# A fused encoder stack on one core: the first tile's last norm computed with features on partitions, and new instruction orders on every engine

## The chip, the cores and the metric

The kernel runs on one NeuronCore of one Trainium2 chip, as a single launch. The metric is the device time of that core in microseconds (us). TensorE is called PE here (its weight loads PEld), VectorE DVE, ScalarE ACT, GpSimd POOL, and SyncE SP; each has its own instruction queue, worked through in order, and they meet only at semaphores.

## The reference, cut to what matters

The input is 64 clips of 375 samples and two channels; each clip gives 4 patches of 128 samples, so there are 256 tokens of 128 features. They pass through five blocks; all of them after the first add to the running value `h`:

```python
h = tok(x, W, b, gamma, beta)                    # patch projection, token norm
h = h + proxy_attention(layernorm(h), proxy)     # 16 proxies, causal within a clip
h = h + product_key_experts(layernorm(h), ...)   # 8 heads, two top-16 of 64 keys, top-16 of the pairs
h = h + clip_attention(layernorm(h), ...)        # below
h = h + gated_experts(layernorm(h), ...)         # 8 experts, the best 2 weighted

def clip_attention(x):
    embs = relu(x @ We1.T + be1) @ We2.T + be2
    kq = relu(x @ Wk1.T + bk1) @ Wk2.T + bk2
    K, Q = kq[..., :128], kq[..., 128:]
    return softmax(Q @ K.T) @ embs               # over the 4 tokens of one clip

def gated_experts(x):
    logits = x @ gate_w + gate_b                 # top 2, softmax over the two
    return sum_e weight_e * (relu(x @ w1_e + b1_e) @ w2_e + b2_e)
```

`layernorm` subtracts the mean over the 128 features and divides by the root of the variance plus 1e-5. All data are float32.

## The kernel before, in words

The 256 tokens are two tiles of 128 tokens, t = 0 and t = 1. Every step is a small function that issues one or a few instructions on one engine and names the semaphores it waits for. Behind the functions of an engine stands a list of calls, written out by hand, that is the order of its queue; nothing else decides the order. Tile 0 runs ahead of tile 1, and DVE works almost without a break through the top-k of tile 0 and then of tile 1: `first_keys` (MAX, the best 8 of 64), `strike_keys` (a MATCH_VALUE_LOAD and a MATCH_REPLACE, which strike those 8), `last_keys` (MAX, the next 8), and the same on the 54 candidate pairs (`first_pairs`, `strike_pairs`, `last_pairs`, `drop_pairs`). POOL builds the pairs and the weights (`build_pairs`, `shift_pairs`, `divide`, `pair_weights`), PE sums the weights of the heads into `chain[t]` (`sum_heads`), DVE multiplies by the gelu (`expert_mix`, tile `expert_t`), and PE adds the expert rows (`expert_up`).

Tile 0 then takes this way. Its third norm is already computed with features on partitions: `expert_up_t` leaves the centred value, turned, in `residual_bank[:, 0:128]`; ACT squares it (`square_h2`), PE multiplies by a matrix of 1/128 so that every row holds the variances of the tokens (`var_rows`), ACT takes Ln and Exp(-0.5 x) (`log_var_rows`, `inverse_std_rows`), and DVE multiplies (`scale_h2_t`) into `xt[:, 0, 0]`. With it PE runs `mlp_hidden`, `keys`, `queries`, `values` and `clip_logits`; DVE takes the maximum (`clip_max`), ACT the exponential (`clip_softmax`, which also gives the sum `total`), PE turns it (`turn_clip`), ACT copies it (`keep_clip_t`), and PE forms `residual_clip` + `clip_output` in `residual_bank[:, 256:384]`, tokens on partitions, not yet divided by `total`.

The last norm of tile 0 is then taken with tokens on partitions: `h_stats(0, 4)`, `variance(0, 4)` on DVE, `log_var(0, 4)`, `inverse_std(0, 4)` on ACT (with 1e-5 times `total` squared as epsilon, from `scale_clip_eps`), `normalize(0, 4)` on DVE, `turn_x(0, 3)` on PE, `keep_xt(0, 3)` on ACT into `xt[:, 0, 1]`. From there come `gate_logits(0)` and the hidden units of the eight experts. `stay_warm(n)` issues n matmuls of 256 columns in bfloat16 on a constant tile `busy`, whose results nobody reads.

Behind `gate_logits(0)` PE's list mixes the experts of tile 0 with the unfinished part of tile 1: `sum_halves(1)`, `sum_heads(1, 2)` and `expert_up(1)` finish its expert rows, `turn_x(1, 2)` turns its third norm, and `mlp_hidden(1, ...)` begins its clip attention. The experts of tile 1 stand last, and DVE adds each expert's share to the output.

## Time and profile before

| | us |
|---|---|
| median of 3 runs | 68.73 (68.24 to 68.96) |
| the profiled execution, whole | 68.47 |
| its span, first to last instruction | 66.5 |
| PE / DVE / ACT / POOL busy in the span | 61.5 / 46.7 / 36.3 / 28.7 |

The span is what the profiler saw on the core; the profiled execution as a whole took 1.97 us more, which lies ahead of the first instruction and behind the last. Instruction and interval times below are from that one execution. A matmul of float32 shows as two MATMUL records (x2). An instruction's record can overlap the next one's on the same engine, so the distance between two starts is what an instruction costs its queue, and its length is what somebody waiting for its result has to wait.

### The profile page before, as it was taken

How to read it: one execution, taken by the hardware profiler on the slowest of the kernel's cores; microseconds unless marked ns; L12 is line 12 of the kernel's file. 1: busy time of each engine (PE TensorE's matmuls, PEld its weight loads, DVE VectorE, ACT ScalarE, POOL GpSimd, SP SyncE). 2: the span in 40 equal slices, each digit the busy share in tenths (PEclk: the TensorE clock that was granted, in tenths of full speed). 3: DMA queues.
4: the chain of work that ended last, by engine and by line, in shares of the span. 5: the costliest groups of instructions: out<-in, count | busy, mean ns of one | idle time of the engine just before them, and what ended most of it. 6: DMA issues, size and time to landing. Idle time of an engine off the chain costs nothing.

```text
span 66.5 us, 1608 instructions
## 1 busy us (share of the span) xinstructions
PE 61.5 (93%) x461; PEld 52.6 (79%) x461; DVE 46.7 (70%) x333; ACT 36.3 (55%) x122; POOL 28.7 (43%) x76
## 2 busy tenths in 40 slices
PE   2999899999998999999999988999999999999940
PEld 2697777988875786577999767899998898999930
DVE  2007869999999999999999978375305096843570
ACT  0704867499999511014454833198672863798300
POOL 6100224520457775207567896027990000099600
PEclk9999999999999999999999999999999999999999
DMA  0979999999700000000000000000000000010001
GB/s 0 271 245 321 356 392 425 411 424 419 281 15 0 0 5 0 0 5 0 15 0 0 0 0 0 0 0 0 15 0 0 0 0 0 0 39 0 0 0 39
DMA packets 2026, 6.11 MB, mean 92 GB/s; under 512 B 225, under 2 KB 1122, under 8 KB 1634
## 3 DMA queue, kind: packets, MB, share of 16 engines
q1 hardware_dynamic: 1730, 5.62, 22.5%
q10 hardware_dynamic: 288, 0.40, 1.8%
q8 instruction: 3, 0.05, 0.3%
q14 instruction: 5, 0.04, 0.2%
HBM read 5.89 MB, written 0.13 MB: 91 GB/s over the span
## 4 chain that ended last, share of the span: by engine, by line
PE 75%; ACT 10%; DVE 9%; issue 2%; ACTq 0%; DVEq 0%
PE wide L786 12%; PE wide L805 8%; PE wide L506 8%; PE wide L704 4%; PE chain L642 4%; PE wide L715 4%; PE wide L617 3%; PE chain L506 3%; PE wide L545 3%; PE wide L734 3%; DVE acc L1572 2%; PE wide L692 2%; ACT L1061 2%; ACT L1059 2%; ACT scores L1050 2%
## 5 line engine op out<-in xcount | busy, mean ns | idle before, releaser
L506 PE MATMUL wide<-busy 128*128 128x256 bf16 x63 | 10.0, 301 | 1.2 <-DVE busy L1272 1.2
L786 PE MATMUL wide<-xt,w 128*128 128x128 f32 x64 | 9.6, 281 | 0.0
L1169 ACT ACTIVATE hid<-wide,later 128x128 f32<-128x128 f32 x32 | 9.3, 366 | 0.6 <-PE wide L786 0.5
L304 POOL TENSOR_TENSOR pairs<-best 128x32 f32<-128x32 f32 (+3 forms) x20 | 4.6, 263 | 9.5 <-DVE best L1392 9.5
L506 PEld LDWEIGHTS wide<-busy 128*128 128x128 bf16 x63 | 6.6, 110 | 2.6 <-DVE busy L1272 1.2
L786 PEld LDWEIGHTS wide<-xt,w 128*128 128x128 f32 x64 | 8.2, 193 | 0.3 <-issue 0.2
L805 PE MATMUL wide<-w,hid 128*128 128x128 f32 x56 | 8.1, 276 | 0.0
L435 POOL TENSOR_TENSOR b_weighed<-b,gate_w 128x1024 f32<-128x1024 f32 x2 | 3.8, 1896 | 9.3 <-DVE gate_w L1557 8.2
L1572 DVE SCALAR_TENSOR_TENSOR acc<-wide,gate_w,acc 128x128 f32<-128x128 f32 x12 | 4.2, 349 | 5.1 <-PE wide L805 4.8
L805 PEld LDWEIGHTS wide<-w,hid 128*128 128x128 f32 x56 | 7.2, 193 | 0.1
L1386 DVE MATCH_REPLACE8 rest<-best,scores 128x64 f32<-128x64 f32 x32 | 6.4, 208 | 0.0
L1392 DVE MAX8 best<-rest 128x8 f32<-128x64 f32 x32 | 5.4, 211 | 0.0
L1381 DVE MAX8 best<-scores 128x8 f32<-128x64 f32 x32 | 5.4, 211 | 0.0
L506 PE MATMUL chain<-busy 128*128 128x256 bf16 x41 | 5.3, 272 | 0.0
L506 PEld LDWEIGHTS chain<-busy 128*128 128x128 bf16 x41 | 4.0, 100 | 1.2 <-issue 0.6
L617 PE MATMUL wide<-keymat,z_t 128*128 128x256 f32 (+1 forms) x20 | 4.8, 355 | 0.0
L961 ACT ACTIVATE lnvar<-mv,eps 128x1 f32<-128x1 f32 x7 | 2.0, 289 | 3.9 <-DVE mv L1288 3.8
L1084 ACT ACTIVATE top_exp<-top_shift,kappa 128x32 f32<-128x32 f32 (+1 forms) x6 | 2.0, 328 | 3.2 <-POOL top_shift L332 3.1
L1050 ACT ACTIVATE scores<-wide 128x256 f32<-128x256 f32 (+1 forms) x10 | 3.0, 342 | 1.0 <-PE wide L617 1.0
L1300 DVE BATCH_NORM_STATS2 stats<-chain 128x6 f32<-128x128 f32 x2 | 0.6, 294 | 4.0 <-PE chain L522 4.0
L617 PEld LDWEIGHTS wide<-keymat,z_t 128*128 128x128 f32 x20 | 2.9, 190 | 0.6 <-issue 0.2
L704 PE MATMUL wide<-xt,mlpw 128*128 128x128 f32 x24 | 3.3, 279 | 0.0
(203 smaller groups left out, 148.6 us busy)
## 6 DMA issues: line engine op xcount, KB each, us to landing
w<-w_dram SPq DMA_DIRECT2D x2, 1024.0 KB, 11.4
mlpw<-mlpw_dram SPq DMA_DIRECT2D x1, 1280.0 KB, 9.2
keyw<-keyw_dram SPq DMA_DIRECT2D x2, 512.0 KB, 6.6
b<-b_dram SPq DMA_DIRECT2D x1, 512.0 KB, 12.7
const<-const_dram ACTq DMA_DIRECT2D x1, 264.5 KB, 3.0
later<-later_dram SPq DMA_DIRECT2D x1, 176.0 KB, 7.1
patches<-patches_dram ACTq DMA_DIRECT2D x1, 128.0 KB, 2.8
tok_w<-tok_w_dram SPq DMA_DIRECT2D x1, 128.0 KB, 2.7
```

What stands on the lines that cost most here:

```text
L304: pool.tensor_tensor(pairs[:, t, hs, at:at + ni * nj].rearrange("p h (i j) -> p h i j", j=nj), best[:, t, hs, 0, i0:i0 + ni].unsqueeze(3). ...
L506: nc.tensor.matmul(bank[:, 0:256], busy[:, 0:128], busy[:, :], start=True, stop=True)
L617: nc.tensor.matmul(score_bank[t][q][:, 0:(h1 - h0) * 2 * KEYS], z_t[:, t, :], keymat[:, h0:h1, :, :].rearrange("f h a k -> f (h a k)"), st ...
L704: last = nc.tensor.matmul(mlp_bank[t][i][:, c * 128:(c + 1) * 128], (wk1_t, we1_t)[i // 2][:, u * 128:(u + 1) * 128], xt[:, t, 0, :], star ...
L786: last = nc.tensor.matmul(hid_bank[n % len(hid_bank)][:, f * 128:(f + 1) * 128], w1[:, e, f, :], xt[:, t, 1, :], start=True, stop=True)
L805: last = nc.tensor.matmul(to[:, 0:D], hid[:, t, e, f, :], w2[:, e, f, :], start=(f == 0), stop=(f == FCH - 1))
L1050: nc.scalar.activation(scores[:, t, h0:h1, :, :].rearrange("p h a k -> p (h a k)"), score_bank[t][q][:, 0:(h1 - h0) * 2 * KEYS], ACT.Copy) ...
L1169: last = nc.scalar.activation(hid[:, t, e, f, :], hid_bank[n % len(hid_bank)][:, f * 128:(f + 1) * 128], ACT.Relu, bias=b1[:, unit:unit + 1])
L1381: nc.vector.max(best[:, t, hd, a, 0:8], scores[:, t, hd, a, :]).then_inc(best8, 1)
L1386: nc.vector.match_replace(rest[:, t, hd, a, :], best[:, t, hd, a, 0:8], scores[:, t, hd, a, :], REMOVED).then_inc(rest_ready, 1)
L1392: nc.vector.max(best[:, t, hd, a, 8:16], rest[:, t, hd, a, :]).then_inc(best16, 1)
L1572: nc.vector.scalar_tensor_tensor(acc[:, t, e + 1, :], expert_bank[t][e][:, 0:D], gate_w[:, t, e:e + 1], before, ALU.mult, ALU.add)\
```

## The change

For tile 0 the last norm is computed with features on partitions. Both terms of the clip attention's output are centred over the features in advance: `sum_bias` (ACT) and `mean_rows(0)` (POOL) give the mean of each row of `h_bias`, `centre_bias` (ACT) subtracts it; `keep_embs(0)` now also sums its rows, `mean_rows(1)` and `centre_embs` do the same for `embs`. PE forms the turned, centred output in `chain[1][:, 256:384]` (`residual_clip_t`, `clip_output_t`), beside the one with tokens on partitions, which is kept for the residual. ACT squares it (`square_h3`), PE adds the rows of the variances to the epsilon (`var3_rows` on top of `eps_rows`, from `square_clip_diag`), ACT takes Ln and Exp, and DVE multiplies (`scale_h3_t`) into `xt[:, 0, 1]`. Gone are, for tile 0, `h_stats`, `variance`, `log_var`, `inverse_std`, `normalize`, `turn_x`, `keep_xt` of the last norm and `scale_clip_eps`. `keep_h3` no longer waits for `normalize` but for `clip_out`, and `sum_halves(1)` waits for `scale_h3_t`, since both use `chain[1]`.

The lists of calls of all four engines are rewritten. The core of the diff:

```diff
+            def mean_rows(i):
+                pool.wait_ge((bias_sum_ready, embs_ready)[i], 1)
+                pool.tensor_scalar(row_mean[:, i:i + 1], centring[:, i:i + 1], -1.0 / D, 1.0,
+                                   ALU.mult, ALU.mult).then_inc(row_mean_ready, 1)
...
             def sum_halves(t):
                 pe.wait_ge(halves_ready, 1)
+                pe.wait_ge(xt_ready[0], 2)
...
+            def residual_clip_t():
+                pe.wait_ge(clip_diag_ready, 1)
+                pe.wait_ge(centred_ready, 1)
+                nc.tensor.matmul(chain[1][:, 256:384], bias_centred[:, :], clip_diag[:, :], start=True, stop=False)
+            def clip_output_t():
+                pe.wait_ge(clip_t_ready, 1)
+                pe.wait_ge(centred_ready, 2)
+                nc.tensor.matmul(chain[1][:, 256:384], embs_centred[:, :], clip_t[:, 0, :],
+                                 start=False, stop=True).then_inc(residual_t_done, 1)
+            def eps_rows():
+                pe.wait_ge(clip_eps_ready, 1)
+                pe.wait_ge(query_ready, 1)
+                pe.wait_ge(consts_set, 1)
+                nc.tensor.matmul(var_bank[:, 128:256], ones[:, :], clip_eps_diag[:, :], start=True, stop=False)
+            def var3_rows():
+                pe.wait_ge(squared_ready, 2)
+                nc.tensor.matmul(var_bank[:, 128:256], mean_ones[:, :], h3_squared[:, :],
+                                 start=False, stop=True).then_inc(var_rows_done, 1)
...
+            def sum_bias():
+                act.wait_ge(h_bias_ready, 1)
+                nc.scalar.activation(bias_copy[:, :], h_bias[:, 0, :], ACT.Copy, accum_out=centring[:, 0:1])\
+                    .then_inc(bias_sum_ready, 1)
+            def centre_bias():
+                act.wait_ge(row_mean_ready, 1)
+                nc.scalar.activation(bias_centred[:, :], h_bias[:, 0, :], ACT.Identity, bias=row_mean[:, 0:1])\
+                    .then_inc(centred_ready, 1)
+            def centre_embs():
+                act.wait_ge(row_mean_ready, 2)
+                act.wait_ge(embs_ready, 1)
+                nc.scalar.activation(embs_centred[:, :], embs[:, 0, :], ACT.Identity, bias=row_mean[:, 1:2])\
+                    .then_inc(centred_ready, 1)
+            def square_clip_diag():
+                act.wait_ge(clip_diag_ready, 1)
+                nc.scalar.activation(clip_eps_diag[:, :], clip_diag[:, :], ACT.Square, scale=math.sqrt(LN_EPS))\
+                    .then_inc(clip_eps_ready, 1)
+            def square_h3():
+                act.wait_ge(residual_t_done, 2)
+                nc.scalar.activation(h3_squared[:, :], chain[1][:, 256:384], ACT.Square)\
+                    .then_inc(squared_ready, 1)
...
             def keep_h3():
+                act.wait_ge(clip_out, 1)
                 act.wait_ge(clip_inv, 1)
-                act.wait_ge(xn_ready[0], 1)
...
+            def scale_h3_t():
+                dve.wait_ge(rstd_rows_ready, 2)
+                nc.vector.tensor_tensor(xt[:, 0, 1, :], chain[1][:, 256:384], rstd3_rows[:, :], ALU.mult)\
+                    .then_inc(xt_ready[0], 1)
...
-            h_stats(0, 4)
-            variance(0, 4)
-            normalize(0, 4)
+            scale_h3_t()
```

DVE in the top-k of tile 0, ahead of the shares of heads 4 and 5 (the first SCALAR_TENSOR_TENSOR `share`); `rest` and `best` from `scores` are by now the keys of tile 1. Before:

```order
L1386 MATCH_REPLACE rest<-best,scores 128x64
L1408 MAX pair_top<-left8 128x8
L1381 MAX best<-scores 128x8 x2
L1386 MATCH_REPLACE rest<-best,scores 128x64 x2
L1437 RECIPROCAL inv16<-norm16 128x2
L1413 MATCH_REPLACE left16<-pair_top,left8 128x54
L1392 MAX best<-rest 128x8 x2
L1430 TENSOR_REDUCE norm16<-top_exp 128x2
L1386 MATCH_REPLACE rest<-best,scores 128x64
L1437 RECIPROCAL inv16<-norm16 128x2
L1422 SCALAR_TENSOR_TENSOR share<-left16,weight 128x108
L1413 MATCH_REPLACE left16<-pair_top,left8 128x54 x2
```

and now:

```order
L1460 MAX best<-scores 128x8
L1492 MATCH_REPLACE left16<-pair_top,left8 128x54 x3
L1509 TENSOR_REDUCE norm16<-top_exp 128x2
L1460 MAX best<-scores 128x8
L1509 TENSOR_REDUCE norm16<-top_exp 128x2
L1516 RECIPROCAL inv16<-norm16 128x2
L1492 MATCH_REPLACE left16<-pair_top,left8 128x54
L1516 RECIPROCAL inv16<-norm16 128x2
L1460 MAX best<-scores 128x8 x3
L1501 SCALAR_TENSOR_TENSOR share<-left16,weight 128x108
L1460 MAX best<-scores 128x8 x2
L1501 SCALAR_TENSOR_TENSOR share<-left16,weight 128x108
```

Between the sums and the shares, four strikes of keys of tile 1 (MATCH_REPLACE `rest`) stood ahead of the first share and now none does; they are issued later.

PE from the end of tile 0's third norm to its clip logits; `L692`/`L705` is a bias matmul, `L704`/`L717` is `mlp_hidden`, `L715`/`L728` are `keys` and `queries` (4 each), `L734`/`L747` is `values`. Before:

```order
L742 MATMUL wide2<-later,const 128x128
L692 MATMUL chain0<-later,const 128x256
L704 MATMUL chain0<-xt,mlpw 128x128 x2
L704 MATMUL wide4<-xt,mlpw 128x128 x2
L704 MATMUL wide5<-xt,mlpw 128x128 x4
L715 MATMUL wide4<-hk,mlpw 128x128 x4
L715 MATMUL wide1<-hk,mlpw 128x128 x4
L734 MATMUL wide5<-mlpw,he 128x128 x4
L749 MATMUL wide2<-kq 128x128
```

and now:

```order
L755 MATMUL wide2<-later,const 128x128
L518 MATMUL wide0<-busy 128x256 x8
L717 MATMUL wide5<-xt,mlpw 128x128 x4
L717 MATMUL wide4<-xt,mlpw 128x128 x2
L717 MATMUL chain0<-xt,mlpw 128x128 x2
L747 MATMUL wide5<-mlpw,he 128x128 x4
L728 MATMUL wide4<-hk,mlpw 128x128 x4
L728 MATMUL wide1<-hk,mlpw 128x128 x4
L518 MATMUL wide0<-busy 128x256 x4
L762 MATMUL wide2<-kq 128x128
```

`values` moved from behind `queries` to ahead of `keys`, and `mlp_hidden` begins with the four units that `values` needs.

ACT from the exponential of the clip logits (`clip_p`) to the turned input of the gate. Before:

```order
L1149 ACTIVATE clip_p,total<-wide2,negmax 128x128
L1074 ACTIVATE expo<-shifted,kappa 128x216
L1142 ACTIVATE embs<-wide5 128x128
L1155 ACTIVATE clip_t<-chain0 128x128
L1084 ACTIVATE top_exp<-top_shift,kappa 128x32
L961 ACTIVATE lnvar<-mv,clip_eps 128x1
L1084 ACTIVATE top_exp<-top_shift,kappa 128x32
L967 ACTIVATE rstd<-lnvar 128x1
L1031 ACTIVATE xt<-chain0 128x128
```

and now:

```order
L1230 ACTIVATE clip_p,total<-wide2,negmax 128x128
L1109 ACTIVATE expo<-shifted,kappa 128x216
L1236 ACTIVATE clip_t<-chain0 128x128
L1161 ACTIVATE embs_centred<-embs,row_mean 128x128
L1119 ACTIVATE top_exp<-top_shift,kappa 128x32
L1167 ACTIVATE clip_eps_diag<-clip_diag 128x128
L1173 ACTIVATE h3_squared<-chain1 128x128
L1119 ACTIVATE top_exp<-top_shift,kappa 128x32
L1179 ACTIVATE ln_var3_rows<-wide1 128x128
L1184 ACTIVATE rstd3_rows<-ln_var3_rows 128x128
```

Three pieces of the new norm (`h3_squared`, `ln_var3_rows`, `rstd3_rows`) and two of its inputs (`embs_centred`, `clip_eps_diag`) stand where `lnvar`, `rstd` and the copy `xt` stood; the copy of `embs` is gone from here, since it now stands ahead of `kq`.

PE over the same stretch, from `turn_clip` to `gate_logits`. Before:

```order
L754 MATMUL chain0<-const,clip_p 128x128
L506 MATMUL wide0<-busy 128x256 x4
L769 MATMUL wide3<-h_bias,clip_diag 128x128
L761 MATMUL wide3<-embs,clip_t 128x128
L506 MATMUL wide0<-busy 128x256 x13
L552 MATMUL chain0<-const,xn 128x128
L506 MATMUL wide0<-busy 128x256 x4
L775 MATMUL chain0<-later,xt 128x8
```

and now:

```order
L767 MATMUL chain0<-const,clip_p 128x128
L518 MATMUL wide0<-busy 128x256 x3
L781 MATMUL chain1<-clip_diag,bias_centred 128x128
L787 MATMUL chain1<-clip_t,embs_centred 128x128
L808 MATMUL wide3<-h_bias,clip_diag 128x128
L774 MATMUL wide3<-embs,clip_t 128x128
L795 MATMUL wide1<-clip_eps_diag,ones 128x128
L800 MATMUL wide1<-h3_squared,mean_ones 128x128
L518 MATMUL wide0<-busy 128x256 x8
L814 MATMUL chain0<-later,xt 128x8
```

Four matmuls of 128 columns came in, the transpose went, and of 21 fillers in this stretch 11 are left.

## Rows read from the trace of the kernel before

**Rows 1.** The page, part 1: busy us (share of the span) xinstructions.

```profile
PE 61.5 (93%) x461; PEld 52.6 (79%) x461; DVE 46.7 (70%) x333; ACT 36.3 (55%) x122; POOL 28.7 (43%) x76
```

**Rows 2.** The chain that ended last, last pieces: start, length, what.

```profile
40.84 0.32 PE chain L775 x2
...
61.62 0.45 PE chain L805 x4
```

**Rows 3.** Timeline of PE: start, length, engine, line, tiles [idle before <-releaser].

```profile
28.53 0.49 PE L662 MATMUL wide<-expert_t,up_centred 128*128 128x128 f32 x2
...
29.38 0.49 PE L669 MATMUL wide<-h_squared,mean_ones 128*128 128x128 f32 x2
...
31.26 0.60 PE L704 MATMUL chain<-xt,mlpw 128*128 128x128 f32 x4
...
34.83 1.06 PE L734 MATMUL wide<-mlpw,he 128*128 128x128 f32 x8
35.72 0.39 PE L749 MATMUL wide<-kq 128*128 128x128 f32 x2
...
37.81 0.39 PE L761 MATMUL wide<-embs,clip_t 128*128 128x128 f32 x2
...
40.77 0.39 PE L775 MATMUL chain<-later,xt 128*128 128x8 f32 x2
...
42.98 0.39 PE L684 MATMUL chain<-rows,expert_t 128*128 128x128 f32 x2
...
45.94 0.71 PE L704 MATMUL wide<-xt,mlpw 128*128 128x128 f32 x4
```

**Rows 4.** Timeline of ACT, 29 to 39 us.

```profile
29.05 0.28 ACT L1095 ACTIVATE h_squared<-wide 128x128 f32<-128x128 f32 x1 [3.22 <-PE wide L662]
29.91 0.37 ACT L1101 ACTIVATE ln_var_rows<-wide,eps 128x128 f32<-128x128 f32 x1 [0.58 <-PE wide L669]
...
30.33 0.31 ACT L1107 ACTIVATE rstd_rows<-ln_var_rows 128x128 f32<-128x128 f32 x1
...
35.03 0.37 ACT L1137 ACTIVATE kq<-wide,later 128x128 f32<-128x128 f32 x1 [0.53 <-PE wide L715]
...
36.47 0.37 ACT L1149 ACTIVATE clip_p<-wide,negmax 128x128 f32<-128x128 f32 x1 [0.27 <-DVE negmax L1493]
...
37.35 0.28 ACT L1155 ACTIVATE clip_t<-chain 128x128 f32<-128x128 f32 x1
```

**Rows 5.** Groups of ACT by line and form: busy us, mean ns.

```profile
L975 ACT ACTIVATE rstd_diag<-const,rstd 128x128 f32<-128x128 f32 x2 | 0.8, 395 | 0.0
```

**Rows 6.** Timeline of DVE, 12 to 36 us.

```profile
12.82 0.61 DVE L1381 MAX8 best<-scores 128x8 f32<-128x64 f32 x4
13.35 0.07 DVE L1386 MATCH_VALUE_LOAD rest<-best,scores 128x8 f32 x1
...
14.12 0.34 DVE L1381 MAX8 best<-scores 128x8 f32<-128x64 f32 x2
...
27.13 0.26 DVE L1422 SCALAR_TENSOR_TENSOR share<-left,weight 128x108 f32<-128x108 f32 x1
...
28.20 0.27 DVE L1445 TENSOR_TENSOR expert_t<-chain,gelu_t 54x128 f32<-54x128 f32 x1
...
30.69 0.27 DVE L1464 TENSOR_TENSOR xt<-wide,rstd_rows 128x128 f32<-128x128 f32 x1
...
35.73 0.08 DVE L1413 MATCH_VALUE_LOAD left<-pair_top,left 128x8 f32 x1
...
36.15 0.29 DVE L1493 TENSOR_REDUCE negmax<-wide 128x1 f32<-128x128 f32 x1 [0.16 <-PE wide L749]
```

**Rows 7.** Busy time by stretch: us, PE, PEld, DVE, ACT, POOL (x), PEclk, DMA share, GB/s.

```profile
20.00:28.00 8.00, 7.64 (x55) 5.41 (x53) 8.00 (x79) 3.16 (x11) 5.01 (x14) 1.00 0.00 1
28.00:36.00 8.00, 8.00 (x66) 7.20 (x66) 7.99 (x71) 3.23 (x10) 4.00 (x14) 1.00 0.02 4
```

**Rows 8.** Timeline of POOL, 24 to 25 us.

```profile
24.64 0.64 POOL L352 TENSOR_TENSOR share<-taken,weight 128x216 f32<-128x216 f32 x1
```

357 lines of the change are left out of this document (185 added, 172 removed).

## Prediction

> **What bounds the kernel now.** I read the page's busy shares first, then the chain that ended last from its end backwards, and then the timelines of the engines side by side around each place where the chain leaves PE. The page has PE at 93% [rows 1], but part of that is filler. The chain says more: from the gate's matmul at 40.84 us until 62.06 us it never leaves PE [rows 2]. So behind `gate_logits(0)` PE has real work without a break, about 21 us of it, and a short tail on DVE. Whatever makes that matmul start earlier shifts all of it; ahead of it PE mostly waits, with fillers in the gaps.
>
> What sets the gate's start? Backwards: `gate_logits(0)` starts at 40.77, `clip_output(0)` at 37.81 [rows 3], so the old last norm costs 2.96 us between them. `clip_max` starts at 36.15, 0.43 after the clip logits' matmul (35.72) [rows 3, 6]. Just ahead of it DVE has a gap of only 0.16 us, and in the stretches 20 to 28 and 28 to 36 us DVE is busy for 8.00 and 7.99 of 8 us [rows 6, 7]. So two chains meet at `clip_max` almost at once: tile 0's on PE and ACT, and DVE's own list of top-k pieces, which it does in order.
>
> **Part 1, DVE's list ahead of tile 0's experts: earlier by 0.77.** Four strikes of tile 1's keys left the space ahead of the shares of heads 4 to 7. Four strikes took 13.35 to 14.12, so 0.19 each; four MAX took 12.82 to 13.35, so 0.13 each [rows 6]. The second share (27.13) moves to 26.36, and `expert_mix(0)` from 28.20 to 27.43. That holds if its inputs are there: by the same walk the POOL weights and PE's sum of heads come 0.1 to 0.2 before DVE wants them. POOL's share of the first four heads (24.64, 0.64 long [rows 8]) stays where it was.
>
> **Part 2, from there to `mlp_hidden`: another 0.23.** Before, `expert_up_t` started at 28.53, and DVE's `scale_h2_t` at 30.69, 2.16 later; then PE began `mlp_hidden` only at 31.26 although the tile was there at 30.96, because fillers and a bias matmul stood in the way [rows 3, 6]. The bias matmul now stands ahead of `var_rows`. So: `expert_up_t` 27.76, tile's scale ready to start at 29.92. DVE's place for it is behind eight strikes and six MAX: 27.43 + 0.19 + 8 x 0.19 + 6 x 0.13 = 29.92. Both meet. `mlp_hidden` starts 0.31 later, 30.23, against 31.26: 1.03 earlier.
>
> **Part 3, but `clip_max` gains only 0.22.** The eight units, keys, queries and values take 4.46 us on PE before (31.26 to 35.72), and ACT's copy of the queries (35.03, 0.37 long) was hidden behind `values` [rows 3, 4]. Now queries are last: 30.23 + 4.46 = 34.69, plus 0.20 until ACT starts (34.83 to 35.03), 0.37 and 0.04: clip logits at 35.30, their result at 35.73. DVE however has the same pieces to do ahead of `clip_max` as before, and was at them without a gap: it ends them at 35.91 (35.73 plus one more step of 0.18). So `clip_max` moves from 36.15 to 35.93. Most of the 1.03 us is spent waiting for DVE.
>
> **Part 4, the new norm: 4.17 in place of 4.62.** Before, `clip_max` to gate is 36.15 to 40.77. Now, from 35.93: `clip_softmax` at 36.29 (0.32 as before, and 0.04 because `top_exp` stands in front of it on ACT); `keep_clip_t` 0.88 later as before (36.47 to 37.35), 37.17 [rows 4]. New on the path is `centre_embs` behind it in ACT's queue. It is not in the trace. From below it costs nothing beyond the copy of `clip_t` (0.28, if ACT had done it first); from above the two do not overlap, 0.28 + 0.40. I take a start 0.15 after the copy's and the 0.395 of `rstd_diag`, which also reads SBUF with an operand by pointer [rows 5]: ready at 37.72, 0.27 later than `clip_t`. `clip_output_t` starts at 37.76. From here `square_h2` is the pattern: PE to ACT 0.52 (28.53 to 29.05), 0.33 until `var_rows` (29.38), 0.53 until Ln (29.91), 0.42 until Exp (30.33), 0.36 until DVE (30.69) [rows 3, 4, 6], and 0.31 for DVE's multiply and the way to PE: 2.47, minus 0.1 because `var3_rows` follows another matmul directly and Ln has no pointer for a bias. The gate starts at 40.1 (37.76 + 2.37). That is 0.65 earlier: 0.22 from part 3, 0.45 from the norm, rounded. `eps_rows`, `square_clip_diag` and the fillers end before they are needed. `sum_bias`, `centre_bias` and POOL's `mean_rows` lie between 30 and 34 us beside PE's matmuls; without that cover each would cost 0.2 to 0.4. `mean_rows(1)` makes POOL's second `build_pairs(1)` wait for `embs`, at about 33.8, which is when its own input comes.
>
> **Part 5, behind the gate: another 0.1.** Before, gate to `expert_up(1)` took 2.21 (42.98) and to `mlp_hidden(1)` 5.17 (45.94) [rows 3]; in this stretch PE has some 0.4 us of small gaps, waiting for `expert_mix(1)` and for ACT. `expert_mix(1)` now stands behind more of the gate's small steps, but expert outputs are nearer to their hidden units. Following the new lists step by step I get 5.05 to 5.15. Bounds: gaps gone, 0.4 faster; `turn_x(1, 2)`, which now just fits behind `expert_hidden(0, 3)`, waits another 0.3. I take 0.1 faster. Behind `mlp_hidden(1)` the same work stands in nearly the same order, and `expert_output(0, 4)` waits some 0.3 for an ACT piece that was moved back; the clip chain of tile 1 runs on beside it, so nothing is lost. The tail on DVE is unchanged.
>
> **Sum.** 0.65 + 0.1 = 0.75 us off the profiled execution's 68.47: 67.7. That execution lies 0.26 below the median of 68.73, whose runs spread by 0.7; the same saving off the median gives 68.0. I predict 67.8.
>
> **Rivals.**
> *DVE's list is only nearly unbroken, and the saving is cut.* If `expert_mix(0)` or `scale_h2_t` finds its input late, every tenth goes straight into `clip_max`, since DVE has no slack before it. `scale_h2_t` has zero margin by my sum. A wait of 0.3 there and 0.1 lost behind the gate leaves 0.35: 68.1 to 68.4. For it: the zero margin. Against: both terms are taken from rows, and part 1 can only be late if POOL is. Chance 0.34.
> *Slower, by the same place.* `scale_h2_t` decides when its input is later than 30.6, so when the four strikes moved away bring nothing (the POOL weights, behind `shift_top` for the last heads, come no earlier than before). DVE then idles 0.7 at it, `clip_max` is at 36.65, and the norm's 0.45 is eaten: the gate is at 40.8, with tile 1's top-k 0.7 later too, which `expert_mix(1)` then shows as a gap on PE: 68.47 + 0.03 + 0.7 = 69.2. Chance 0.06.
> *PE's own work is the bound.* The row has PE busy for 61.5 of 66.5 us [rows 1]. If that were all needed work, four matmuls of 0.22 more and one transpose of 0.16 less add 0.72: 69.2. Against it: the lists have 104 fillers before and 94 now, so the added work takes the place of idle work. The Trainium skill (Perfetto Trace Analysis, Identifying the Most-Contended Engine) says to optimize the engine with the highest occupancy first, but also that PE's busy share is a poor measure; by the first half this change would not help. Chance 0.03.
> *More than forecast.* `centre_embs` and Ln at their lower bounds (0.3) and the gaps behind the gate gone (0.3): 67.2. Chance 0.15.
> My forecast, 67.5 to 68.1, has 0.42.
>
> **How the numbers follow.** About 1% (0.69 us) is what a measurement of this kernel can tell from no change, and my 0.75 lies just above that. Faster by over 1%: nearly all of "more than forecast", two thirds of the forecast's own case and, counting that the shift may be larger where PE's fillers no longer end late, a part of the first rival: 0.52. Within 1%: 0.39. Slower by over 1%: 0.09. The range 67.2 to 68.5 leaves out the slower rivals and the ends.
>
> **What would show it.** `expert_mix(0)` at 27.4 and `scale_h2_t` at 29.9 with no idle before them (part 1, 2); `clip_max` at 35.9 right behind the last strike, with the clip logits done earlier (3); clip_max to gate 4.2, with `embs_centred` ending 0.3 after `clip_t` (4); `mlp_hidden(1)` at 45.1 (5). An idle time of DVE between 13 and 36 us would make the prediction wrong, or a granted clock below the 1.00 that all stretches show now [rows 7].

## The result, and the profile of the changed kernel

The changed kernel took 68.35 us in the median of 20 runs (67.83 to 70.47), the kernel before 68.84 in the median of 20 on the same chip. The ratio is 0.9941, with a 95% interval of 0.9912 to 0.997: 0.41 us faster, between 0.21 and 0.61. Ratios, their intervals and the means of the time outside the span below leave out the slow runs, those more than 1.5% above the fastest of their kernel (one of the 20 here, the 70.47), and the profiled executions of changed_again and early_clip were such runs, though their milestones agree with those of the other traces. The profiled execution took 68.64 us with a span of 66.5, as long a span as that of the kernel before. So the two traces have to be laid side by side before they say anything.

The page, part 1, of the changed kernel, against [rows 1]: busy us (share of the span) xinstructions.

```profile
PE 61.8 (93%) x458; PEld 53.5 (80%) x458; DVE 46.8 (70%) x331; ACT 38.1 (57%) x128; POOL 29.0 (44%) x77
```

The timeline of DVE in the changed kernel: start, length, engine, line, tiles [idle before <-releaser]. L1379 is `token_stats`, L1460 `first_keys`, L1524 `expert_mix`, L1543 `scale_h2_t`, L1492 the strikes and drops of pairs, L1578 `clip_max`, L1501 `pair_weights`, L1549 `scale_h3_t`.

```profile
5.23 0.30 DVE L1379 BATCH_NORM_STATS2 stats<-chain 128x6 f32<-128x128 f32 x1 [3.98 <-PE chain L534]
...
6.63 0.30 DVE L1379 BATCH_NORM_STATS2 stats<-chain 128x6 f32<-128x128 f32 x1 [0.50 <-PE chain L534]
...
13.23 0.48 DVE L1460 MAX8 best<-scores 128x8 f32<-128x64 f32 x3
...
27.94 0.26 DVE L1524 TENSOR_TENSOR expert_t<-chain,gelu_t 54x128 f32<-54x128 f32 x1
...
30.44 0.27 DVE L1543 TENSOR_TENSOR xt<-wide,rstd_rows 128x128 f32<-128x128 f32 x1
...
36.31 0.19 DVE L1492 MATCH_REPLACE8 left<-pair_top,left 128x54 f32<-128x54 f32 x1
36.54 0.29 DVE L1578 TENSOR_REDUCE negmax<-wide 128x1 f32<-128x128 f32 x1
...
40.07 0.40 DVE L1501 SCALAR_TENSOR_TENSOR share<-left,weight 128x108 f32<-128x108 f32 x1 [0.22 <-POOL weight L353]
40.49 0.29 DVE L1549 TENSOR_TENSOR xt<-chain,rstd_rows 128x128 f32<-128x128 f32 x1
...
64.23 0.35 DVE L1657 SCALAR_TENSOR_TENSOR acc<-chain,gate_w,acc 128x128 f32<-128x128 f32 x1
```

Of the kernel before, the two statistics and the last add of DVE, and `project(1)` of PE:

```profile
5.23 0.30 DVE L1300 BATCH_NORM_STATS2 stats<-chain 128x6 f32<-128x128 f32 x1 [3.98 <-PE chain L522]
...
6.05 0.29 DVE L1300 BATCH_NORM_STATS2 stats<-chain 128x6 f32<-128x128 f32 x1
...
64.11 0.35 DVE L1572 SCALAR_TENSOR_TENSOR acc<-chain,gate_w,acc 128x128 f32<-128x128 f32 x1
```

```profile
5.37 0.61 PE L522 MATMUL chain<-tok_w,patches 128*128 128x128 f32 x4
```

The first thing to see is in the first three rows of DVE. DVE's first top-k starts at 13.23 here and at 12.82 before [rows 6]. Tile 0's statistics start at 5.23 in both; tile 1's come at 6.05 before, and at 6.63 here, after 0.50 of idle time in which DVE waited for PE's `project(1)`. Its four matmuls start at 5.42, 5.75, 5.96 and 6.18 here (the first row of PE below), and at 5.37, 5.48, 5.60 and 5.71 before. Until some moment PE starts such matmuls 0.21 us or more apart, and from then on 0.11. That moment was 6.39 in this trace and 5.37 in that of before, and it lay between 3.9 (centre_early) and 6.7 (changed_again) in the traces of kernels made from the changed one, whose lists are the same up to there, so it belongs to the execution and not to the change. The granted clock is 1.00 in both all along, and no trace shows what sets the moment. I therefore measure every later start from DVE's first top-k. Counted so, `clip_max` is at 23.31 (36.54 - 13.23), against 23.33 before, and the gate at 27.61 against 27.95.

The timeline of PE in the changed kernel. L534 is `project`, L717 `mlp_hidden`, L747 `values`, L728 `keys` and `queries`, L762 `clip_logits`, L787 `clip_output_t`, L800 `var3_rows`, L814 `gate_logits`, L663 `sum_halves`, L697 `expert_up`, L844 `expert_output`.

```profile
5.42 1.18 PE L534 MATMUL chain<-tok_w,patches 128*128 128x128 f32 x4
...
30.77 1.61 PE L717 MATMUL wide<-xt,mlpw 128*128 128x128 f32 x12
32.21 0.61 PE L717 MATMUL chain<-xt,mlpw 128*128 128x128 f32 x4
32.65 1.12 PE L747 MATMUL wide<-mlpw,he 128*128 128x128 f32 x8
33.61 1.95 PE L728 MATMUL wide<-hk,mlpw 128*128 128x128 f32 x16
...
36.01 0.49 PE L762 MATMUL wide<-kq 128*128 128x128 f32 x2
...
38.45 0.46 PE L787 MATMUL chain<-clip_t,embs_centred 128*128 128x128 f32 x2
...
39.42 0.39 PE L800 MATMUL wide<-h_squared,mean_ones 128*128 128x128 f32 x2
...
40.84 0.39 PE L814 MATMUL chain<-later,xt 128*128 128x8 f32 x2 [0.16 <-DVE xt L1549]
...
41.70 0.42 PE L663 MATMUL chain<-const,halves 128*54 128x128 f32 x2
...
43.04 0.39 PE L697 MATMUL chain<-rows,expert_t 128*128 128x128 f32 x2
```

And the timelines of ACT and of POOL: the copy of the queries (L1214), the clip softmax (L1230), the copy of `clip_t` (L1236), `centre_embs` (L1161), the square (L1173) and its logarithm (L1179); on POOL `join_halves` of tile 1 (L382).

```profile
35.59 0.37 ACT L1214 ACTIVATE kq<-wide,later 128x128 f32<-128x128 f32 x1 [0.53 <-PE wide L728]
...
36.87 0.37 ACT L1230 ACTIVATE clip_p<-wide,negmax 128x128 f32<-128x128 f32 x1
...
37.74 0.28 ACT L1236 ACTIVATE clip_t<-chain 128x128 f32<-128x128 f32 x1
37.91 0.39 ACT L1161 ACTIVATE embs_centred<-embs,row_mean 128x128 f32<-128x128 f32 x1
...
38.95 0.28 ACT L1173 ACTIVATE h_squared<-chain 128x128 f32<-128x128 f32 x1 [0.23 <-PE chain L787]
...
39.84 0.28 ACT L1179 ACTIVATE ln_var_rows<-wide 128x128 f32<-128x128 f32 x1 [0.41 <-PE wide L800]
```

```profile
41.14 0.28 POOL L382 TENSOR_TENSOR halves<-paired 128x54 f32<-128x54 f32 x1
```

`clip_max` to the gate is 4.30 us (40.84 - 36.54), before 4.62 [rows 3, 6]. The gate gains 0.34; behind it `mlp_hidden(1)` comes 5.22 later, 5.17 before, and the last add of DVE is 0.29 earlier than before, by the same count from the first top-k.

### The profile page after: what moved, and what is told of

It is laid out like the page before. It is cut to its first block, busy times and chain, and to the rows that moved or that the text cites. A ratio compares the mean times of both kernels' runs of the same rounds, so it can differ in the third digit from the quotient of the medians.

```text
span 66.5 us, 1611 instructions
## 1 busy us (share of the span) xinstructions
PE 61.8 (93%) x458; PEld 53.5 (80%) x458; DVE 46.8 (70%) x331; ACT 38.1 (57%) x128; POOL 29.0 (44%) x77
## 4 chain that ended last, share of the span: by engine, by line
PE 62%; DVE 31%; ACT 2%; issue 2%; DVEq 0%
PE wide L825 11%; PE wide L518 9%; PE wide L844 8%; DVE rest L1465 8%; DVE best L1460 5%; PE wide L717 5%; DVE best L1471 4%; PE wide L728 4%; PE wide L747 3%; PE chain L534 3%; DVE left L1492 2%; DVE left L1481 2%; DVE acc L1657 2%; PE wide L557 2%; DVE pair_top L1487 1%
## 5 line engine op out<-in xcount | busy, mean ns | idle before, releaser
L518 PE MATMUL wide<-busy 128*128 128x256 bf16 x57 | 9.2, 308 | 1.2 <-DVE busy L1357 1.2
L825 PE MATMUL wide<-xt,w 128*128 128x128 f32 x64 | 9.0, 279 | 0.0
L844 PE MATMUL wide<-w,hid 128*128 128x128 f32 x56 | 8.5, 280 | 0.2
L844 PEld LDWEIGHTS wide<-w,hid 128*128 128x128 f32 x56 | 7.2, 191 | 0.5 <-issue 0.3
L1460 DVE MAX8 best<-scores 128x8 f32<-128x64 f32 x32 | 5.3, 210 | 0.0
L518 PE MATMUL chain<-busy 128*128 128x256 bf16 x37 | 4.5, 272 | 0.0
L428 POOL TENSOR_TENSOR h_centred<-h,mv 128x128 f32<-128x128 f32 x2 | 0.8, 399 | 7.4 <-DVE mv L1368 7.4
L1379 DVE BATCH_NORM_STATS2 stats<-chain 128x6 f32<-128x128 f32 x2 | 0.6, 298 | 4.5 <-PE chain L534 4.5
L717 PE MATMUL wide<-xt,mlpw 128*128 128x128 f32 x24 | 3.4, 284 | 0.0
L717 PEld LDWEIGHTS wide<-xt,mlpw 128*128 128x128 f32 x24 | 2.9, 191 | 0.4 <-DVE xt L1543 0.3
```

The source lines that it names most:

```text
L518: nc.tensor.matmul(bank[:, 0:256], busy[:, 0:128], busy[:, :], start=True, stop=True)
L717: last = nc.tensor.matmul(mlp_bank[t][i][:, c * 128:(c + 1) * 128], (wk1_t, we1_t)[i // 2][:, u * 128:(u + 1) * 128], xt[:, t, 0, :], star ...
L825: last = nc.tensor.matmul(hid_bank[n % len(hid_bank)][:, f * 128:(f + 1) * 128], w1[:, e, f, :], xt[:, t, 1, :], start=True, stop=True)
L844: last = nc.tensor.matmul(to[:, 0:D], hid[:, t, e, f, :], w2[:, e, f, :], start=(f == 0), stop=(f == FCH - 1))
L1460: nc.vector.max(best[:, t, hd, a, 0:8], scores[:, t, hd, a, :]).then_inc(best8, 1)
```

## Where each kernel stands

The starts below are those of each kernel's trace, less the start of its first top-k on DVE; `halves` is the end of POOL's `join_halves(1)`, mix1 is `expert_mix(1)`, mlp1 the first `mlp_hidden(1)`, last the last add. "Span" is the median over all runs of that kernel, "ratio" that of the times to those of the kernel before.

```
                clip_max  gate  halves  mix1   mlp1   last | span  ratio [95%]
before             23.33 27.95   28.45  29.72  33.12  51.29 | 66.5
after              23.31 27.61   28.19  29.37  32.83  51.00 | 66.2  0.9941 [0.9912, 0.9970]
changed_again      23.30 27.59   28.17  29.36  32.82  50.99 | 66.3  0.9924 [0.9873, 0.9975]
norm_only          23.32 27.62   28.37  29.38  32.96  51.13 | 66.35 0.9909 [0.9864, 0.9955]
orders_only        23.31 27.93   28.42  29.70  33.16  51.32 | 66.5  0.9895 [0.9856, 0.9934]
hidden_first       23.31 27.60   28.19  29.37  32.77  50.93 | 66.25 0.9917 [0.9877, 0.9956]
centre_early       23.31 27.49   28.18  29.25  32.71  50.88 | 66.0  0.9865 [0.9815, 0.9915]
centre_var         23.30 27.48   28.17  29.24  32.71  50.87 | 66.2  0.9998 [0.9953, 1.0043]
units_old          23.19 27.52   28.10  29.29  32.75  50.91 | one run
max_early          23.30 27.67   28.36  29.43  32.90  51.06 | one run
scale_first        23.31 27.38   28.41  29.36  32.83  50.99 | one run
early_clip         22.52 27.63   28.33  29.39  32.85  51.02 | 66.2  0.9945 [0.9902, 0.9988]
all_first          22.52 26.66   28.33  29.29  32.68  50.84 | 66.0  0.9899 [0.9845, 0.9954]
fill               22.53 26.67   28.34  29.29  32.86  52.43 | 67.45 1.0071 [1.0026, 1.0116]
fill_relu          22.53 26.67   28.34  29.29  32.87  51.64 | 66.85 1.0033 [0.9970, 1.0096]
fill_only          23.30 27.61   28.18  30.26  33.83  52.61 | 67.55 1.0122 [0.9957, 1.0287]
```

Two things make this table readable. Counted from the first top-k, a milestone repeats within 0.02 us between two traces of one program (after and changed_again), while whole times repeat within several tenths. And the column "last" follows the spans (15.2 us less) within 0.15 us, but for fill and fill_only (0.2 and 0.3), while the ratios don't: the time less the span, averaged over a kernel's runs, lay between 1.80 (fill_only) and 2.35 us (centre_var), at 2.10 and 2.11 in the two groups of runs of the changed kernel, and for the kernel before between 2.19 and 2.32 us in five groups. No trace shows what lies there. I judge mechanisms by the milestones, and use a ratio only where it is far from 1.

## The experiments

**The two halves of the change.** norm_only keeps the old lists and puts in only the new norm, with the copy of `embs` moved ahead of `clip_softmax`; orders_only keeps the old norm in the new lists.

```diff
  PE, norm_only, the list of before:
+            residual_clip_t()
+            clip_output_t()
             residual_clip()
             clip_output(0)
-            stay_warm(13, wide[0])
-            turn_x(0, 3)
-            stay_warm(4, wide[0])
+            eps_rows()
+            var3_rows()
+            stay_warm(8, wide[0])
             gate_logits(0)
```

> Only the new norm: the call lists are those of before, with the old norm's calls of tile 0 replaced by the new ones, and the copy of embs moved ahead of clip_softmax. Theory 1 (the two halves add up): in the trace after, clip_max to gate took 4.30 us against 4.62, so this kernel has clip_max where it was (36.15 in a trace with the start of before) and the gate 0.3 us earlier, and its time is 0.2 to 0.4 us below before (ratio 0.994 to 0.997). Theory 2 (the orders did it; the norm's gain is taken back behind the gate, where tile 1's weights come at their own time): the gate is 0.3 earlier, but expert_up(1) and mlp_hidden(1) hardly move, and the time is within 0.15 of before.

> Only the new call lists, with the old norm of tile 0 in them (tokens on partitions, with the epsilon from the clip total). Theory 1: clip_max is no earlier than before, measured from the start of DVE's top-k, because the clip logits' result and DVE's own list both end there; clip_max to gate is 4.6 again; the time is within 0.15 us of before. Theory 2: the time is 0.3 to 0.4 below before, like the whole change. My prediction would have it at 0.22 (clip_max) plus 0.1 (behind the gate) = 0.3 below before.

The norm alone gives 0.33 at the gate (27.62), the orders alone 0.02 (27.93), and together 0.34. In neither does `clip_max` move. But only 0.16 of the norm's 0.33 arrives at the end (51.13 against 51.29), since gate to `mlp_hidden(1)` grows from 5.17 to 5.34; with the new lists it is 5.22. The orders alone bring nothing (51.32); with the norm they are worth another 0.13. Theory 1 holds at the gate, and theory 2 for half of the gain behind it. The ratio of orders_only speaks against "nothing", but its span is that of before, 66.5: its time outside the span was 1.91 us, 2.25 for the kernel before in the same group of runs. What the ratio shows lies there, and its cause is open.

**Who holds `clip_max`.** units_old puts `values(0)` last on PE again, with the relus on ACT and DVE, the copy of `embs` and POOL's `mean_rows(1)` moved to fit, and takes away the fillers ahead of the clip logits; max_early puts `clip_max` one piece forward on DVE.

```diff
  PE, units_old:
-            mlp_hidden(0, 2)
-            mlp_hidden(0, 0)
             mlp_hidden(0, 1)
-            values(0, 0, 2)
-            values(0, 2, 4)
+            mlp_hidden(0, 0)
+            mlp_hidden(0, 2)
             keys(0, 0, 2)
...
             queries(0, 2, 4)
-            stay_warm(4, wide[0])
+            values(0, 0, 2)
+            values(0, 2, 4)
             clip_logits(0)
  DVE, max_early:
             drop_pairs(1, 2)
-            drop_pairs(1, 3)
             clip_max(0)
+            drop_pairs(1, 3)
```

> The changed kernel with the hidden units, keys, queries and values of tile 0 in the order of before (values last, beside ACT's copy of the queries), and no fillers ahead of the clip logits. This asks who holds clip_max. Theory A (PE's chain: the new place of values puts the copy of the queries and a weight load on the path): from mlp_hidden(0) to the clip logits it is 4.46 again (after: 5.24), their result is there 0.9 us earlier, and clip_max moves only by the 0.11 that DVE's own list then leaves, to 23.20 us behind DVE's first top-k (after: 23.31). Theory B (DVE's list alone holds it): clip_max stays at 23.31.

> The changed kernel with clip_max one piece earlier in DVE's list, ahead of drop_pairs(1, 3) (0.18 us). Theory A (PE's chain holds clip_max; the logits are there only 23.27 us behind the first top-k): clip_max stays at 23.27 to 23.31, and DVE waits 0.2 to 0.3 in front of it. Theory B, and my prediction: clip_max moves to 23.12, 0.19 earlier, and the gate with it.

The timeline of DVE in max_early, then that of PE in units_old:

```profile
35.44 0.19 DVE L1492 MATCH_REPLACE8 left<-pair_top,left 128x54 f32<-128x54 f32 x1
35.85 0.29 DVE L1578 TENSOR_REDUCE negmax<-wide 128x1 f32<-128x128 f32 x1 [0.23 <-PE wide L762]
```

```profile
30.30 0.71 PE L717 MATMUL chain<-xt,mlpw 128*128 128x128 f32 x4
...
34.86 0.39 PE L762 MATMUL wide<-kq 128*128 128x128 f32 x2
```

Both are as theory A has it. With one piece less ahead of it `clip_max` stays at 23.30 and DVE waits 0.23 for PE. With the old order of units it is 4.56 from `mlp_hidden(0)` to the clip logits in place of 5.24 (my number was 4.46), and `clip_max` moves by 0.12, to 23.19, where DVE's own list ends. So in the changed kernel PE's chain holds it by 0.12 us, with DVE right behind. Each of the two ran once, so only the milestones are read.

**What is on the way from `clip_max` to the gate.** centre_early moves `centre_embs` ahead of `clip_softmax`; centre_var moves it further, ahead of `top_exps(1, 0)`, and puts `var3_rows` ahead of `residual_clip`.

```diff
  ACT:
             keep_queries(0)
+            centre_embs()          (centre_var)
             top_exps(1, 0)
+            centre_embs()          (centre_early)
             clip_softmax(0)
             pair_exp(1, 1)
             keep_clip_t(0)
-            centre_embs()
```

> The changed kernel with centre_embs moved on ACT from behind keep_clip_t to ahead of clip_softmax, where ACT had 0.58 us without work and the input was there 1.5 us before. Theory 1 (this activation, 0.39 long and behind the copy of clip_t, is what clip_output_t waits for): clip_output_t starts 0.04 to 0.1 behind the end of clip_t, 0.28 to 0.4 us earlier against clip_max than after (1.91 there); clip_max to gate falls from 4.30 to about 4.0, and the time is 0.2 to 0.3 us below after. Rival (the gate comes earlier, but the weights of tile 1, halves on POOL and share on DVE, had only 0.28 us in hand and hold the work behind it): gate as above, expert_up(1) earlier by 0.1 or less, and the time less than 0.1 below after.

> The changed kernel with two moves: centre_embs on ACT directly behind keep_queries(0), so that it runs in the gap before top_exps(1, 0) and delays neither that nor clip_softmax (where it stood in centre_early it did: clip_max to clip_softmax 0.55 us against 0.33); and on PE residual_clip and clip_output(0) behind var3_rows. Theory: clip_output_t now waits for the copy of clip_t alone and starts 1.57 us behind clip_max (after: 1.91), var3_rows follows the square directly, 0.78 to 0.85 us behind clip_output_t (after: 0.97), clip_max to gate is 3.75 to 3.9 (after: 4.30), and the last add of DVE, measured from DVE's first top-k, is 0.3 to 0.5 earlier than after. Rival: with the gate at 0.4 earlier the weights of tile 1 are late; sum_halves(1) then starts at its old time, and expert_up(1) gains 0.28 at most.

ACT in centre_early:

```profile
35.71 0.35 ACT L1119 ACTIVATE top_exp<-top_shift,kappa 128x64 f32<-128x64 f32 x1 [0.58 <-POOL top_shift L343]
35.96 0.39 ACT L1161 ACTIVATE embs_centred<-embs,row_mean 128x128 f32<-128x128 f32 x1
36.26 0.35 ACT L1230 ACTIVATE clip_p<-wide,negmax 128x128 f32<-128x128 f32 x1
```

My placement was poor: the gap in which I wanted the work ends when POOL releases `top_exps(1, 0)` at 35.71, so `centre_embs` behind it pushes the softmax to 0.55 behind `clip_max` (35.71 in that trace), and the gate gains 0.12. centre_var has it in the gap, and `clip_output_t` is 1.64 behind `clip_max` instead of 1.91 (1.57 expected). The gate gains the same 0.13 all the same, and `clip_max` to the gate is 4.18, where 3.75 to 3.9 was expected. DVE in centre_var:

```profile
39.42 0.39 DVE L1501 SCALAR_TENSOR_TENSOR share<-left,weight 128x108 f32<-128x108 f32 x1 [0.26 <-POOL weight L353]
39.73 0.28 DVE L1549 TENSOR_TENSOR xt<-chain,rstd_rows 128x128 f32<-128x128 f32 x1
```

The square roots were there at 39.45 (ACT's Exp starts at 39.14 and is 0.31 long), but DVE stood in `pair_weights(1, 1)`, which had waited 0.26 for POOL's weights of tile 1, and `scale_h3_t` comes behind it in the list, 0.31 later. That is a wait that neither theory had. In the changed kernel it is hidden by 0.11 us only: share at 26.84, plus 0.31, against `scale_h3_t` at 27.26.

A second expectation of centre_var failed as well. With `residual_clip` and `clip_output(0)` moved away, `var3_rows` was to come 0.78 to 0.85 behind `clip_output_t`; it came 0.88 behind, 0.46 behind the square's start, as in the changed kernel (0.47). PE in centre_var:

```profile
38.09 0.49 PE L795 MATMUL wide<-clip_eps_diag,ones 128*128 128x128 f32 x2 [0.17 <-ACT clip_eps_diag L1167]
38.41 0.39 PE L800 MATMUL wide<-h_squared,mean_ones 128*128 128x128 f32 x2
```

The square was there at 38.23, but `eps_rows` stands ahead of `var3_rows` and had waited for `square_clip_diag`, which stands on ACT behind `top_exps(1, 1)`, an exponential of tile 1.

**Taking the gate's queue places away.** scale_first adds `scale_h3_t` ahead of `pair_weights(1, 1)` to centre_var. early_clip has values last, `clip_max` four pieces forward, `centre_embs` directly behind `clip_softmax`, `top_exps(1, 0)` and `pair_exp(1, 1)` behind `keep_clip_t`, `spread_clip_total` earlier on POOL and `var3_rows` ahead of `residual_clip`; all_first also takes the waits for tile 1 out of the way of the norm.

```diff
  ACT, all_first:
             keep_clip_t(0)
+            top_exps(1, 0)
+            square_clip_diag()
+            pair_exp(1, 1)
+            square_h3()
             top_exps(1, 1)
+            log_var3_rows()
+            inverse_std3_rows()
             top_exps(1, 2)
  DVE, all_first:
             weight_inverse(1, 1)
+            scale_h3_t()
             weight_total(1, 2)
             weight_inverse(1, 2)
             pair_weights(1, 1)
-            scale_h3_t()
  PE, all_first:
             expert_hidden(0, 0)
+            expert_hidden(0, 1)
             sum_halves(1)
             sum_heads(1, 2)
-            expert_hidden(0, 1)
+            expert_hidden(0, 2)
             expert_up(1)
             expert_output(0, 0)
             expert_output(0, 1)
-            expert_hidden(0, 2)
             expert_hidden(0, 3)
```

> All of it on top of the change: values last (as in units_old), clip_max ahead of the last four pieces of DVE's list (drop_pairs(1, 1) to drop_pairs(1, 3)), centre_embs directly behind clip_softmax, top_exps(1, 0) and pair_exp(1, 1) behind keep_clip_t, spread_clip_total ahead of take_pairs(1), and var3_rows ahead of residual_clip. Theory (the gate's start is passed on): clip_max at 22.5 behind the first top-k, gate at 26.3 to 26.6 (after: 27.61), and the last add 0.6 to 1.0 earlier. Rival (tile 1's weights take over): the gate is as early, but halves of tile 1 come no earlier than after (28.19), expert_up(1) stands at 29.6 to 30.1 as before, PE waits up to 1 us ahead of it in sum_halves, and the last add is at most 0.4 earlier than after.

> centre_var with one more move: scale_h3_t ahead of pair_weights(1, 1) in DVE's list. In centre_var clip_output_t came 0.28 us earlier and the gate only 0.13: DVE had waited for POOL's weight of tile 1 (its share at 39.42 of that trace) and stood at scale_h3_t only at 39.73, while the square roots were there at 39.45. Theory (the gate is held by a wait for tile 1 that stands ahead of it in DVE's queue): scale_h3_t starts as soon as its input is there, the gate is another 0.2 to 0.3 us earlier, 27.2 to 27.3 behind the first top-k, and halves of tile 1 are 0.1 later. Rival (ACT's copies and PE's eps_rows hold it as well): the gate moves by less than 0.1.

> early_clip, in which clip_output_t stood 1.0 us earlier than after and the gate not at all, with every wait for tile 1 taken out from ahead of tile 0's norm: on ACT square_clip_diag and square_h3 ahead of top_exps(1, 1), Ln and Exp ahead of top_exps(1, 2); on DVE scale_h3_t ahead of weight_total(1, 2) and pair_weights(1, 1); on PE, since tile 1's halves come no earlier, expert_hidden(0, 1) ahead of sum_halves(1) and expert_hidden(0, 2) ahead of expert_up(1). Theory (those queue places held the gate): gate at 26.5 to 26.8 behind the first top-k (after: 27.61), and the last add 0.5 to 0.9 earlier than after; time 0.5 to 0.9 below after. Rival (tile 1's chain has become the bound): the gate as early, but expert_up(1) at 29.4 to 29.9, PE with gaps ahead of mlp_hidden(1), and the last add at most 0.3 earlier.

In early_clip `clip_output_t` was at 24.23, 0.99 earlier than after, and the gate at 27.63, not earlier at all. ACT of early_clip shows the first half of why, the square behind an exponential that waits for POOL:

```profile
37.90 0.32 ACT L1118 ACTIVATE top_exp<-top_shift,kappa 128x32 f32<-128x32 f32 x1 [0.48 <-POOL top_shift L343]
...
38.33 0.26 ACT L1172 ACTIVATE h_squared<-chain 128x128 f32<-128x128 f32 x1
```

The other half is DVE's `pair_weights(1, 1)` again. scale_first frees DVE's place, but the gate gains only 0.10 on centre_var (0.2 to 0.3 expected, less than 0.1 by the rival, that ACT's copies and `eps_rows` hold it too), and POOL's halves are 0.24 later because the share is: `expert_mix(1)` moves from 29.24 to 29.36, and the last add loses 0.12. all_first frees all places and confirms its theory at the gate: 26.66, 0.95 earlier than after. And then the rival takes it: the last add is 0.16 earlier, no more. Of the kernels that ran more than once, centre_early and all_first have the shortest spans, 66.0, with ratios of 0.9865 and 0.9899; both intervals overlap that of the change, so only the last add, 0.12 and 0.16 earlier, sets them ahead of it. Of all_first PE and POOL:

```profile
39.52 0.31 PE L814 MATMUL chain<-later,xt 128*128 128x8 f32 x2
39.69 1.14 PE L825 MATMUL wide<-xt,w 128*128 128x128 f32 x8
41.25 0.42 PE L663 MATMUL chain<-const,halves 128*54 128x128 f32 x2 [0.42 <-POOL halves L382]
...
44.84 0.33 PE L564 MATMUL chain<-const,xn 128*128 128x128 f32 x1 [0.51 <-DVE xn L1372]
```

```profile
40.91 0.28 POOL L382 TENSOR_TENSOR halves<-paired 128x54 f32<-128x54 f32 x1
```

PE waits 0.42 for the halves of tile 1, which end at 28.33, and 0.51 for tile 1's norm. The table has the rule: wherever `sum_halves(1)` follows the gate and one expert directly and its input is there, `expert_mix(1)` is 1.76 or 1.77 behind the gate, and `sum_halves(1)` 0.86 or 0.87 behind it. Where the halves held `sum_halves(1)`, in scale_first and all_first, it started 0.05 and 0.06 behind their end. With halves at 28.18 a gate earlier than about 27.37 is therefore of no use without other work in the gap; after's gate at 27.61 had 0.24 left.

**Other work in the gap.** hidden_first only moves one expert unit; fill, fill_relu and fill_only move several units of tile 0 ahead of `mlp_hidden(1)`.

```diff
  PE, hidden_first:
             expert_output(0, 0)
+            expert_hidden(0, 2)
             expert_output(0, 1)
-            expert_hidden(0, 2)
  PE, fill, against all_first:
             expert_hidden(0, 1)
+            expert_hidden(0, 2)
             sum_halves(1)
             sum_heads(1, 2)
-            expert_hidden(0, 2)
+            expert_hidden(0, 3)
             expert_up(1)
...
-            expert_hidden(0, 3)
+            expert_hidden(0, 4)
+            expert_output(0, 2)
             turn_x(1, 2)
-            expert_hidden(0, 4)
+            expert_output(0, 3)
             mlp_hidden(1, 0)
```

> The changed kernel with expert_hidden(0, 2) ahead of expert_output(0, 1) in PE's list, since the trace after has PE waiting about 0.3 to 0.5 us at 43.6 for the relu of expert 1. Theory 1 (a real loss of the new order): PE's gap goes, gate to mlp_hidden(1) stays bounded by tile 1's norm at 5.1 to 5.2, but 0.2 to 0.4 us more expert work stands ahead of it, and the time is 0.2 to 0.3 us below after. Rival (PE's gap is only moved, to the turn of tile 1's xn or to mlp_hidden(1), which then waits for the same xt): the time is within 0.1 us of after.

> all_first, in which the gate stood 0.95 us earlier than after and the last add only 0.16, with PE's gaps behind the gate (0.42 ahead of sum_halves(1), 0.51 ahead of turn_x(1, 2)) filled with tile 0's experts: expert_hidden(0, 2) ahead of sum_halves(1), expert_hidden(0, 3) ahead of expert_up(1), expert_output(0, 2) and (0, 3) ahead of mlp_hidden(1); the relus of experts 0 and 1 and keep_h3 ahead of gate_softmax on ACT, and the adds of experts 2 and 3 on DVE directly behind add_expert(0, 1). Theory (tile 1's chain now sets mlp_hidden(1), and work of 0.445 us a unit can be taken from behind it): mlp_hidden(1) stays at 32.7 to 32.9 behind the first top-k, and the last add comes 0.6 to 0.9 earlier than in all_first, at 49.9 to 50.2. Rival (the units moved ahead are missed as cover behind mlp_hidden(1), where PE then waits for tile 1's clip attention and its norm): the last add at 50.5 or later.

> fill, with ACT's list fitted to it. In fill PE waited 1.17 and 0.88 us for the relus of experts 5 and 6, which stood on ACT behind keep_clip_t(1) and behind the square roots of tile 1's last norm. Here expert_relu(0, 5) stands ahead of clip_softmax(1), expert_relu(0, 6) and (0, 7) ahead of log_var(1, 4), and on PE expert_output(0, 5) directly behind clip_output(1), with expert_output(0, 6) and (0, 7) ahead of turn_x(1, 3). Theory 1 (fill failed by its queue places alone; an earlier gate lets work be taken from behind mlp_hidden(1)): gate_logits(1) at 42.1 to 42.4 behind the first top-k, the last add at 50.0 to 50.3 (all_first: 50.84, after: 51.00), time 0.7 to 1.0 below after. Theory 2 (the expert units are needed as cover there; tile 1's own chain behind mlp_hidden(1) is the bound): PE still has gaps of over 0.8 us in all between clip_output(1) and gate_logits(1), and the last add is at 50.8 or later.

> The changed kernel, its gate where it was (27.61 behind the first top-k), with only the lists behind the gate of fill_relu. It asks whether those lists alone give what fill_relu gives. Theory 1: with the gate at 27.6 the two hidden units now ahead of sum_halves(1) hold it back by 0.6 us (29.1 instead of 28.5), expert_up(1) and mlp_hidden(1) come 0.5 to 0.7 later than after (33.3 to 33.5), and the last add is within 0.3 of after. Rival: the lists alone give it, the last add at 50.4 or earlier.

hidden_first comes out at its rival's bound: the last add is 0.07 earlier. PE's gap of some 0.4 us at 43.6 goes, but 0.25 of the time that it frees turns up ahead of `turn_x(1, 2)`, which waits for tile 1's norm. fill misses badly, 1.43 later than after. PE in fill, behind tile 1's clip output:

```profile
54.77 0.71 PE L844 MATMUL wide<-w,hid 128*128 128x128 f32 x4 [1.17 <-ACT hid L1249]
```

This and a second wait of 0.88 are for relus behind other things in ACT's list, a mistake of my list. fill_relu mends it, and the gaps there shrink:

```profile
55.11 0.71 PE L844 MATMUL wide<-w,hid 128*128 128x128 f32 x4 [0.27 <-ACT hid L1249]
```

Yet from `mlp_hidden(1)` to `gate_logits(1)` it takes 10.55 us, against 9.83 in before, after and all_first, although one unit of 0.45 less stands between them (53.78 to 54.23 in fill_relu). The last add is 0.64 later than after. That looks like theory 2, that the units were wanted as cover for tile 1's own steps. But PE's gaps between `clip_output(1)` and `gate_logits(1)` are 0.73 us in all, somewhat under the 0.8 that theory 2 named, and ACT in fill_relu shows what made tile 1's own steps later:

```profile
51.26 0.63 ACT L1249 ACTIVATE hid<-wide,later 128x128 f32<-128x128 f32 x2 [1.02 <-PE wide L825]
51.77 0.40 ACT L1229 ACTIVATE clip_p<-logits,negmax 128x128 f32<-128x128 f32 x1
...
54.43 0.63 ACT L1249 ACTIVATE hid<-wide,later 128x128 f32<-128x128 f32 x2 [0.68 <-PE wide L825]
54.94 0.29 ACT L995 ACTIVATE lnvar<-mv,eps 128x1 f32<-128x1 f32 x1
```

`clip_max(1)` had ended at 51.42 and `variance(1, 4)` at 54.43, so `clip_softmax(1)` started 0.35 and `log_var(1, 4)` 0.51 behind its input, each behind relus that the list puts ahead of it; in after both started 0.03 behind theirs. These 0.80 us are more than the 0.72 by which the stretch grew. So the lists that were to fill the gap held tile 1 by queue places of their own, and missing cover is not shown. Whether some better order would use the early gate stays open; three orders tried don't settle it. fill_only shows that the same lists behind a gate that is not earlier cost much more (`sum_halves(1)` 0.9 later, the last add 1.61 later than after, where theory 1 had 0.6 and at most 0.3). The early gate is worth 0.97 to these lists, and 0.16 to those of all_first.

**The start, once more.**

> The changed kernel once more, unaltered, for its time beside fill on the same chip and for a second trace. Expected: from DVE's first top-k on every milestone as in the first trace (clip_max at 23.31, gate at 27.61, last add at 51.00), within 0.03; and the first top-k at the later of two sums, 7.59 behind the first statistics of tile 0 or 6.60 behind those of tile 1, whose patches come by DMA. Rival: the 0.41 by which the first trace's top-k started late belongs to the new order, and shows again whatever the two loads do.

DVE in changed_again:

```profile
5.26 0.30 DVE L1379 BATCH_NORM_STATS2 stats<-chain 128x6 f32<-128x128 f32 x1 [4.00 <-PE chain L534]
...
6.98 0.30 DVE L1379 BATCH_NORM_STATS2 stats<-chain 128x6 f32<-128x128 f32 x1 [0.82 <-PE chain L534]
...
13.58 0.35 DVE L1460 MAX8 best<-scores 128x8 f32<-128x64 f32 x2
```

The program is unaltered, tile 1's patches came later still (PE waited for their DMA until 5.95), and the first top-k is 6.60 behind tile 1's statistics. In the traces with the new front the first top-k is at the later of the two sums, to 0.02 us. Before has 7.59 behind tile 0's (12.82 - 5.23) [rows 6], all_first too, with tile 1's statistics only 0.82 behind tile 0's in both. The 0.41 of the first trace was the start of one execution, not the change: there by PE's slower pace in `project(1)`, here by that and the wait for the patches. norm_only, with the old front, had its first top-k 6.52 behind tile 1's statistics, so the old list may stand a late load better by 0.08 or more; this was not tried by itself.

## The prediction against the runs

The predicted 67.8 us was too low: the median is 68.35. It lies in the range (67.2 to 68.5), but the step from before is 0.41 us (0.29 in the trace), not 0.75. The choice of 67.8 between 67.7 and 68.0 put it 0.93 below the 68.73 of three runs, further than the sum of 0.75 went. Step by step, my times less 12.82:

- **Part 1** held nearly. `expert_mix(0)` at 14.61 expected, 14.71 found: 0.67 of the 0.77 (28.20 - 12.82 = 15.38 before).
- **Part 2** held. `scale_h2_t` at 17.10, found at 17.21 with DVE in unbroken work up to it; `mlp_hidden(0)` at 17.41, found at 17.54, 0.90 earlier than before.
- **Part 3 failed.** I wrote that DVE holds `clip_max` at 23.11, with the logits there at 22.91. They were there at 23.27, 0.36 later than the sum. Of this 0.13 is the later `mlp_hidden(0)`. Another 0.16 is the stretch up to ACT's copy of the queries, 4.82 in place of 4.66: I had carried the 4.46 over from the old order, and with `mlp_hidden(0, 2)` and `values` in front their groups took 1.44 and 0.96 in place of 1.34 and 0.89. Nearly all of the rest is the clip logits themselves: 0.49 long right behind the copy and the fillers, where I had 0.43 until `clip_max` (their row was 0.39 with the copy long done [rows 3]). max_early and units_old show PE as the holder. The sum re-used durations from an order in which ACT's steps were covered. It also had the end of DVE's list too early: the row of `clip_max` before shows DVE free 0.16 ahead of 36.15 [rows 6], at 35.99 and not 35.91, which is 23.17; in units_old, where nothing else holds it, `clip_max` stands at 23.19. Of the 0.20 lost here 0.08 is this reading and 0.12 is PE.
- **Part 4** was mis-sized by 0.13: 4.30 for 4.17. `embs_centred` ended 1.76 behind `clip_max`, as worked out (1.79), but PE started on it 0.15 after that and not 0.04: 0.08 in sum. Behind `clip_output_t` the terms were off both ways, 2.39 in place of 2.37: `var3_rows` came 0.47 behind the square's start in place of 0.33, and Ln and Exp gave it back. The square was there at 39.23, but `residual_clip`, `clip_output` and `eps_rows` stood ahead in PE's queue, one behind the other from 38.75 on; with the first two moved away, in centre_var, the wait of `eps_rows` took their place. The last 0.03 is rounding, 40.13 taken as 40.1. The norm's own saving, 0.32 for my 0.45, is seen alone in norm_only. Here too a limit was missed: DVE's `pair_weights(1, 1)` keeps the gate from starting before about 27.48, where centre_early and centre_var both stopped; my gate was at 27.28.
- **Part 5 had the wrong sign**: 5.22 in place of 5.07, PE losing some 0.4 us to a wait for the relu of expert 1 behind `expert_up(1)`. hidden_first got back 0.07. From `mlp_hidden(1)` to the end of PE's last matmul it is 17.9 in both, as I wrote.

In sum 0.20 was lost at `clip_max`, 0.13 in the norm and 0.15 behind the gate: 0.48 of my 0.75, which leaves the trace's 0.29 but for rounding. That the times differ by 0.41 is within their interval. The median spans differ by 0.3, and the mean time outside the span was 2.10 after and 2.19 to 2.32 before; why is open.

Of the rivals, "the saving is cut" had the right size (68.1 to 68.4) by another mechanism: DVE's list did not break (busy 8.00 of 8.00 us from 20 to 28 and again from 28 to 36), PE's did. "Slower by the same place" and "PE's own work is the bound" did not happen. The Trainium skill (Perfetto Trace Analysis, Identifying the Most-Contended Engine) says to optimize the engine of the highest occupancy first, and that matmul busy share is not a good measure of how close PE is to its roofline. By the first alone this change would not help; the runs agree with the caution, since PE went from 61.5 to 61.8 us busy [rows 1] and the kernel became faster.

What I did not ask at all is what else arrives where the gate goes. "All of it is shifted with the gate" was the claim in the first part. all_first disproves it: 0.95 us at the gate, 0.16 at the end. My own forecast would have met that bound too, by 0.09, had its gate been right: 27.28, where 27.37 is the earliest of use.

## What to carry to other kernels

When a path is shortened, list for its new time every instruction that stands ahead of each of its steps in the same engine's queue, and what that one waits for. Here waits that belonged to the other tile (a share on DVE, an exponential on ACT) held the gate, and none of them showed as a wait of the gate's own. And ask what meets the path behind its end: the slack of the second chain (0.24 us here) caps what the first can give, and a list that fills the new gap with work from later can put that work, or its relus, ahead of the second chain's own steps. Take a stretch's duration from another order only if what hid its hand-overs is still there.

## What the runs showed of the chip

- One execution's start can hide a change as large as this one: tile 1's statistics began 0.82 to 1.72 us behind tile 0's in the traces of these kernels, depending on when a load landed, which the change does not touch, and on when PE went from 0.21 to 0.11 us between the starts of its float32 matmuls (at 3.9 us in centre_early, at 6.7 in changed_again, at a granted clock of 1.00 all along). Counted from a fixed event behind the loads, two traces of one program agreed within 0.02 us over 51 us.
- The time outside the span, as the mean of a kernel's runs, was 1.80 to 2.35 us in the kernels tried, a difference between builds of more than the gain studied here. Between five groups of runs of the kernel before it differed by 0.13 us, and between two of the changed kernel by 0.01.
- The float32 matmul of the clip logits, 128 columns, had its result 0.39 us after its start in before, directly behind `values`, and 0.49 in after, behind fillers and the copy of the queries, at a granted clock of 1.00 in both. The fresh operand alone doesn't make the difference: `var3_rows` in after, on a square that ACT had just written, took 0.39 directly behind another matmul.
